# Dense expert stages: ScalarE forms the normalised rows by scale and shift in place of VectorE

### What is the reference?

```python
def _layernorm(x):                       # no gain, no bias, eps 1e-5
    return (x - mean(x)) / sqrt(var(x) + eps)

def _L0_ffn_ref(x, router_w, router_b, expert_w, expert_b):
    xt = x.reshape(-1, 128)
    logits = xt @ router_w.T + router_b          # 8 experts
    probs = softmax(logits)
    idx = argmax(logits)
    w = probs[idx]
    y_all = einsum('td,efd->tef', xt, expert_w) + expert_b
    return y_all[idx] * w

x = x + _L0_ffn_ref(_layernorm(x), ...)
```

### What was edited?

POOL makes, beside `rstd`, a `shift` of -mean x rstd, with two more small operations on 128x4 tiles (`nm`, `shift`). The four DVE operations a step that formed `r` as (x - mean) x rstd go, and four ACT operations form it as x x rstd + shift. ACT does them before `prepare_rT` of the same step, behind the first `weigh` of the step before.

```diff
@@ gpsimd
-            pool.wait_ge(s["zero"], 2)
+            pool.memset(minus[:, :, :], -1.0).then_inc(s["zero"], 1)
+            pool.wait_ge(s["zero"], 3)
             def prepare(i, par):
                 pool.wait_ge(s["mv"], i + 1)
                 pool.tensor_tensor(ve[:, :, :], mv[:, :, :, 1], eps[:, :, :], ALU.add).then_inc(s["vareps"], 1)
                 pool.wait_ge(s["vareps"], i + 1)
+                pool.tensor_tensor(nm[:, :, :], mv[:, :, :, 0], minus[:, :, :], ALU.mult).then_inc(s["nm"], 1)
+                finished(pool, s["r"], i - 1)
                 pool.tensor_tensor(rstd[:, :, :], ve[:, :, :], half[:, :, :], ALU.pow).then_inc(s["rstd"], 1)
+                pool.wait_ge(s["nm"], i + 1)
+                pool.wait_ge(s["rstd"], i + 1)
+                pool.tensor_tensor(shift[:, :, :], nm[:, :, :], rstd[:, :, :], ALU.mult).then_inc(s["shift"], 1)
@@ vector
+                finished(v, s["shift"], i - 1)
                 each(lambda u, h: v.bn_stats(st[:, u, h, :], xv[:, i, u, h, :])).then_inc(s["stats"], 1)
...
-                finished(v, s["rt"], i - 1)
-                v.wait_ge(s["rstd"], i + 1)
-                each(lambda u, h: v.tensor_scalar(r[:, u, h, :], xv[:, i, u, h, :], mv[:, u, h, 0:1], rstd[:, u, h:h + 1],
-                                                 ALU.subtract, ALU.mult)).then_inc(s["r"], 1)
                 beside(4)
@@ scalar
+            def prepare_r(i):
+                finished(act, s["rt"], i - 1)
+                act.wait_ge(s["shift"], i + 1)
+                for u in range(U):
+                    for h in range(NT):
+                        last = act.activation(r[:, u, h, :], xv[:, i, u, h, :], ACT.Identity, bias=shift[:, u, h:h + 1],
+                                              scale=rstd[:, u, h:h + 1])
+                last.then_inc(s["r"], 1)
             def prepare(i, par):
+                prepare_r(i)
                 prepare_rT(i, par)
...
                 weigh(i, par, 0)
                 if ahead:
+                    prepare_r(i + 1)
                     prepare_rT(i + 1, 1 - par)
                     prepare_exp(i + 1)
                 weigh(i, par, 1)
```

More of the change, by code:

```diff
@@ L862, in moe0_phase @@
     with ExitStack() as ctx:
-        s = semaphores(nc, ctx, name, "zero tick stats mv vareps rstd r rt rT lg lgb mx d eq rank best hot sum ex w ws wst "
+        s = semaphores(nc, ctx, name, "zero tick stats mv vareps rstd nm shift r rt rT lg lgb mx d eq rank best hot sum ex w ws wst "
                                       "wsT bias bx acc all side ptick part added")
@@ L874, in moe0_phase @@
         rstd = sb("rstd", [P, U, NT])
+        minus = sb("minus", [P, U, NT])
+        nm = sb("nm", [P, U, NT])
+        shift = sb("shift", [P, U, NT])
         r = sb("r", [P, U, NT, C])
```

### Where does the old version spend its time?

The page is one execution under the profiler, slowest core; times in us unless marked ns, Lnnn a source line. Parts: engine busy times, 40 slices in busy tenths (PEclk is TensorE's granted clock), DMA queues, the critical chain, the costliest instruction groups (busy, mean ns, idle before and its releaser), DMA issues. The chain is left out here.

```text
span 2326.7 us, 44139 instructions
## 1 busy us (share of the span) xinstructions
PE 1909.1 (82%) x14950; PEld 1341.7 (58%) x14950; DVE 1450.3 (62%) x4268; ACT 1142.3 (49%) x2593; POOL 1129.9 (49%) x1968
## 2 busy tenths in 40 slices
PE   7987999998685887878699987899857888879990
PEld 6876888886442343434355554788623444458880
DVE  6997888883674455557478883432267888624232
ACT  3434555554342676734256654444325666654440
POOL 2524555553344555434467757254277554623425
PEclk9998999999887889988699996999958998779995
DMA  8000000000000000000000001577400000136772
GB/s 264 1 1 1 1 1 1 1 1 1 1 0 0 1 1 2 1 1 0 0 2 2 2 6 33 153 202 207 139 19 17 4 1 2 33 101 195 205 197 79
DMA packets 93938, 109.44 MB, mean 47 GB/s; under 512 B 12944, under 2 KB 76832, under 8 KB 93600
## 3 DMA queue, kind: packets, MB, share of 16 engines
q1 hardware_dynamic: 85536, 89.96, 13.3%
q0 software_dynamic: 8192, 16.79, 2.5%
HBM read 78.14 MB, written 28.57 MB: 46 GB/s over the span
## 5 line engine op out<-in xcount | busy, mean ns | idle before, releaser
L1967 ACT ACTIVATE a2prob<-PS 128x512 f32<-128x512 f32 x256 | 146.1, 600 | 88.6 <-PE PS L1736 88.5
L1504 DVE TENSOR_REDUCE a2mx<-PS 128x4 f32<-128x1024 f32 x128 | 156.0, 1219 | 42.8 <-PE PS L1712 41.6
L2418 POOL DMA_INDIRECT gy<-rows_out,pos x96 | 90.9, 947 | 139.1 <-DMA rows_out<-m1byo 55.7
L1504 DVE TENSOR_REDUCE a1mx<-PS 128x6 f32<-128x768 f32 x128 | 122.2, 954 | 53.0 <-PE PS L1719 51.2
L1970 ACT ACTIVATE a0prob<-PS 128x1024 f32<-128x1024 f32 x128 | 127.3, 1027 | 51.8 <-PE PS L1736 51.3
L1967 ACT ACTIVATE a1prob<-PS 128x384 f32<-128x384 f32 x256 | 114.9, 492 | 64.1 <-PE PS L1736 63.4
L241 DVE SCALAR_TENSOR_TENSOR cv_y<-cv_gl,k_conv_w,cv_y 128x256 f32<-128x256 f32 x320 | 131.3, 478 | 19.1 <-ACT cv_y L349 10.9
L280 PE MATMUL PS<-cv_rT,cv_diag 128*128 128x256 f32 x640 | 143.0, 383 | 0.0
L1329 POOL TENSOR_SCALAR_AFFINE_SELECT a1prob<-a1prob 128x256 f32<-128x256 f32 x256 | 98.5, 413 | 82.3 <-ACT a1prob L1967 81.4
L280 PEld LDWEIGHTS PS<-cv_rT,cv_diag 128*128 128x128 f32 x640 | 121.8, 192 | 17.1
L2449 DVE TENSOR_SCALAR m1bhid<-PS,m1bwr 128x256 f32<-128x256 f32 x92 | 40.3, 479 | 131.3 <-PE PS L2541 131.3
(11 more groups left out here) (523 smaller groups left out, 5413.9 us busy)
## 6 DMA issues: line engine op xcount, KB each, us to landing
m1awr<-in_wtab SPq DMA_DIRECT2D x46, 514.0 KB, 3.9
m1bwr<-in_wtab SPq DMA_DIRECT2D x46, 514.0 KB, 3.9
rows_in<-cv_blank SPq DMA_DIRECT2D x46, 128.0 KB, 2.1
m1axin<-rows_in SPq DMA_DIRECT2D x46, 128.0 KB
rows_out<-m1ayo SPq DMA_DIRECT2D x46, 128.0 KB, 2.0
m1bxin<-rows_in SPq DMA_DIRECT2D x46, 128.0 KB
rows_out<-m1byo SPq DMA_DIRECT2D x46, 128.0 KB, 1.9
X<-in_x SPq DMA_DIRECT2D x4, 512.0 KB, 6.2
```

The costliest lines, as they stand in the source:

```text
L1504: v.tensor_reduce(mx[:, 2 * j:2 * j + 2, :], MB[:, :, 0:SEG * seg_len].rearrange("p h (s n) -> p h s n", n=seg_len), AX.X, ALU.max).then_i ...
L1967: act.activation(prob[:, h % RING, 0:n_prob], SB[(b * NH + h) % NSB][:, 0:n_prob], ACT.Exp, scale=scale).then_inc(s["exp"], 1)
L2418: pool.indirect_dma_start(gy[:, (u * HALF + t) % GY, k, :], None, ys[u], bass.IndirectOffsetOnAxis(ap=pos[:, u, k, t:t + 1], axis=0))\
```

### How fast was the old version?

| | before |
|---|---|
| median of 3 runs | 2321.9 us (2316.49 to 2325.26) |
| the profiled execution, its own time | 2328.39 us |
| its span in the trace | 2326.7 us |
| granted TensorE clock, mean | 0.89 |
| first dense stage (`m0a`) in the trace | from about 612 us |
| second dense stage (`m0b`) in the trace | from about 1005 us |

### Did it help?

The edit cost 0.93% of the run time.

| | before | changed |
|---|---|---|
| median of 18 runs | 2318.69 us (2306.4 to 2333.97) | 2338.24 us (2328.99 to 2352.6) |
| ratio | | 1.0093, 95% interval 1.0071 to 1.0114 |
| the profiled execution, its own time | 2328.39 us | 2352.81 us |
| its span | 2326.7 us | 2351.1 us |
| granted clock, mean | 0.89 | 0.883 |

The change makes the kernel slower by 0.93% by the ratio, which is some 21.6 us; the medians lie 19.6 us apart. Single executions of the changed kernel go from 2328.99 us at a clock of 0.896 to 2352.6 us at 0.885. The profiled one is longer than all of them, so its trace may show more than the usual loss.

What follows compares the result with a forecast made beforehand. The prediction took PE to wait for the normalised tiles in the steady steps of both dense stages. It summed 5.5 + 2.8 - about 1 = some 7 us more, 0.3%, to 2329 us, with 8 chances in 10 between 2317 and 2340.

Steps and rivals of the forecast that it cites:

- How late r comes in the steady steps: Steady steps of both dense stages: r ready at about 664.8, not 664.96; transposes 2.9 us after the products, before 3.0.
- The steady steps hardly change: Later steps of both dense stages: r about as late as before; DVE's freed time lies in its wait for PE.
- The first steps lose 2.7 us a stage: Start of each dense stage: second step loses 1.9 us, r behind ACT's weighings; opening step another 0.8; 5.5 for two stages.
- some 1.4 us a stage: PE gets an idle stretch one step earlier, so its clock may fall one step earlier; 2.8 us in the sum.
- The other side: PE idles a few tenths less before each transpose, clock no longer falls: 1.4 us back in six steps of two stages, 2312 us.

### Why was the prediction wrong?

The main cause of the measured outcome is the place in ScalarE's queue of the four operations that form `r`, the normalised tiles of the next step: they stand behind eight weighings that themselves wait for PE's last products. So in every step PE waits 3.0 us from the start of its bias products to the transposes of `r`, and such waits cost clock beside their own length. With the four moved ahead of the weighings, on the same engine, the kernel took 0.9938 of the time of before (0.9918 to 0.9959), against 1.0093 (1.0071 to 1.0114) for the change as made.

- **The time.** Forecast was 2329 us, some 7 us or 0.3% more. Measured was 0.93% more, with a median of 2338.24 us against 2318.69. The direction was right, the size nearly three times what was forecast. That the time lies in the range of 2317 to 2340 is no merit of the sum, whose terms add up to 7 us where the traces show 21.5.
- **How late r comes in the steady steps: right, partly by luck.** The prediction put the transposes 2.9 us behind the end of the last products, from a row of the same form of operation elsewhere in the kernel. In a late step of the changed kernel the transposes start at 702.33 and the last products end at 697.53 + 1.88 = 699.41, thus 2.92 us. The four operations start 0.40 us apart, not 0.33, and take 1.68 us, not 1.5, but the first starts 0.16 us before the last weighing ends, and the two errors cancel.
- **"The steady steps hardly change": wrong, and this step is the one that failed.** Waits of 2.65 and 3.1 us in turn became 2.99 us each. That alone is 1.0 us more a stage where the prediction had about half a microsecond less. But PE's work behind the waits, up to the next bias products, which the prediction held fixed but for one more fall of the clock, grew from 9.2 to 10.8 us a step to anything between 9.1 and 13.4 us, as the granted clock stayed at half speed for up to 9.4 us in a step where it had been 2.8 to 3.0. When the first two preparations of a stage were put back on VectorE, the kernel still took 1.0099 of the time of before (1.0058 to 1.014). With PE's idle time filled by ten transposes of the identity in that same kernel it was 0.9959 (0.9929 to 0.999), against 0.9934 (0.9904 to 0.9963) for the kernel before with the same filling. So what the later steps lose is mainly clock.
- **The first steps lose 2.7 us a stage: right in size.** The opening is 1.0 us longer (forecast 0.8) and the second step waits 2.0 us more (forecast 1.9), 3.0 us a stage.
- **Clock, "some 1.4 us a stage": mis-sized.** This term of the sum was four to five times too small. In the traces it is 6.1 and 7.3 us a stage, 13.4 us of 21.5 where 2.8 were forecast. Of the 14 us that the sum lacks, this term makes some 10.6, the steady waits 3.1, and the first steps 0.5. Filling PE's idle time in both kernels brings them from 0.93% to 0.43% apart, so by the ratios the clock is about half of the loss, with wide intervals. The prediction took the clock of the kernel before for one fall of fixed length a step.
- **Missing: what the change does to the order of work elsewhere.** GpSimd's part alone, the two small operations `nm` and `shift` made but not read and `r` formed on VectorE as before, took 0.9938 of the time of before (0.9908 to 0.9967). In its trace the first of GpSimd's additions to X comes behind the first of VectorE's operations on `r`, so that one of the four is held up and not two (2.06 us for four instead of 2.87). The change then throws this away by taking the four off VectorE. Against that base the move to ScalarE multiplies the time by 1.0093 / 0.9938 = 1.0156, a loss of about one and a half per cent. With the four ahead of the weighings it costs nothing against it: both kernels took 0.9938, with waits of 1.9 to 2.5 us in the steady steps.
- **The other side.** The prediction saw a way to a gain, 2312 us: PE would idle less before each transpose and the clock would no longer fall. That did not come about here, but in good part it did in the kernel with `r` ahead of the weighings, 2308.12 us against 2323.75 for the kernel before beside it: it has steps of 11.98 us at a clock of 1.00 beside steps in which the clock still fell.

What is not settled: why a fall lasts about 3 us in one step and 9.4 us in another, with the same wait of 2.99 us before both. The changed kernel's trace has both kinds, and no run here tells what picks one. So it is shown that the lost clock goes away with PE's idle time, but not why waits of nearly the same length cost so much more of it after the change.

### What carries over to other kernels?

Before work is given to a less busy engine, look at what stands ahead of it in that engine's queue and at what that waits for in turn; busy shares (ACT 49%, DVE 62%) said nothing of it here. Where PE waits in every step, price the wait and the clock as two terms, and give the clock term a range: filling the idle time of both kernels with throw-away transposes tells them apart. A side effect of a change, here two small operations more on GpSimd, can be worth as much as the change, so run its parts alone.

### What did the runs show of the hardware?

- After PE had idled 1.5 to 2.0 us before the transposes, the clock fell to 0.50 in 23 of 26 places in the traces of the kernel before and the changed one, and it stayed there for 2.8 to 9.4 us while PE was busy without a break. After 0.9 to 1.3 us of idle, in the kernel with `r` ahead of the weighings and in the one with GpSimd's part alone, it fell in 8 of 13. With the changed kernel's wait filled to 0.6 us of idle it stayed at 1.00 in all 14 later steps. The Trainium skill, page "TensorE: Matmul & The Clock Gate", section "What's actually happening", says that the half rate is the default state and activity releases it. The trace of the changed kernel agrees: the clock is at 0.50 while PE idles ahead of the first dense stage, and goes to 1.00 at about 627 us, after PE's work has begun at 618.20.
- Ten transposes that fill PE's idle time, 1.31 us together and useless in themselves, made the kernel before faster by 0.66% (0.9934, 0.9904 to 0.9963).
- Scale and shift of a 128x128 f32 tile on ScalarE takes 477 to 542 ns each, 0.40 us apart in a row of four (1.65 to 1.68 us); the VectorE form, (x - mean) x rstd, takes 0.34 us each and 1.11 us for four when POOL is quiet, 2.87 us when POOL adds at the same time.
